# Attention with four-head groups in turn: diagonal score pieces for the row maxima masked in SBUF instead of by products on TensorE

## The chip, the cores and the metric

One Trainium2 chip, one core of it. The metric is the device time of one execution in microseconds (us). The engines are TensorE (PE; its weight loads are shown apart as PEld), VectorE (DVE), ScalarE (ACT), GpSimd (POOL) and SyncE (SP), which here issues DMAs.

## What is computed

One sequence of 2048 tokens with 256 features, f32, goes through two attention layers, each followed by the same mixture of experts (64 experts, the top 8 of each token, and a shared expert). 16 heads of 16 features. Cut to what matters:

```
x = x + attention_a(layernorm(x))      # per head: scores = q k^T, causal, + slope * (j - i), / sqrt(16)
x = x + experts(layernorm(x))
x = x + attention_b(layernorm(x))      # k and v through 64 latent features; scores = q k^T, / sqrt(16), causal
x = x + experts(layernorm(x))
w = softmax(scores); out = (w @ v) @ Wo + bias
```

## The kernel before

**The core of an attention layer.** The projection of a layer writes q and k, each split into a high and a low part, from staging tiles (`part_hi`, `part_lo`) to rows in DRAM (`q_rows`, `k_rows`, line 933). They are loaded back as operands `Qp` and `Kp` (line 913) for one group of four heads at a time: G = 4 groups, two pairs of operand tiles, used in turn. `Kp[0]` is part of the tile `contextT`, and the trace names it so. The queries are cut into 4 blocks of 512 (4 tiles of 128 rows each), so a layer has 16 pieces of work (g, b), called blocks here: group g, queries of block b, and the keys up to and with block b.

A block goes through two passes. In the *maxima* pass PE makes scores with queries on the partitions, one PSUM bank of 512 columns at a time (`max_banks`, three banks in turn, lines 1592 to 1610), and DVE reduces each bank to maxima (`chunk_max`, lines 2055 and 2061). I call one such bank with its reduction a *maximum*; a block has 16 b + 10 of them, a layer 544. After the block's last one DVE forms the negated row maximum (`neg_max`, line 2071), PE transposes it (*turn*, line 1618), DVE splits it (`neg_hi`, `neg_lo`, lines 2081 and 2083), and SP writes it by four DMAs into spare rows of `Qp` (line 947). In the second pass PE makes the transposed scores (*qk*, line 1632, two double banks `exp_banks`), which come out with the maximum subtracted. ACT takes their exp (line 1275) into one of three `probs` tiles. GpSimd sets what lies above the diagonal to zero (`affine_select`, line 1117), and PE multiplies with the values (*pv*, line 1646). ACT copies the sums out (line 1284), PE transposes them (*ctx*, line 1656), and DVE divides (lines 2093, 2097). When a block b has been through all groups, *turn_ctx* (line 1663) and *project* (line 1482) make the attention output.

**The diagonal.** In the maxima pass, the 128 x 128 square on the diagonal is masked on PE itself. After each product that ends on the diagonal, two small bf16 products add -1e30 above it: the identity `ident16` times the constant `cut16` (line 1610). A block has 16 such products, so 32 mask products, in 10 banks.

**The order.** Every engine walks through one list made by `core_plan()` (line 126), a greedy planner with fixed costs. `BLOCKS` (line 44) is the order of the blocks: groups 0, 1, 2 with b rising, then group 3 with b falling.

```
BLOCKS = [(g, b) for g in range(G) for b in (UP if g < G - 1 else DOWN)]
...
diagonal = [(hh, [(0, 1, b), (1, 1, b)]) for hh in range(2)]
diagonal += [(hh, [(p, 0, b), (p, 2, b)]) for p in range(2) for hh in range(2)]
diagonal += [(hh, [(p, 3, b)]) for p in range(2) for hh in range(2)]
```

In these lists an entry (p, r, c) is one product of pair p, query tile r and key block c. The program order counts, per layer, 544 maxima, 320 double banks of scores (qk), 160 units of pv. I call the time from a block's first scores to the next block's first scores a *stage*. Before (0,0)'s first scores there are 18 maxima (the *start*), and from the first scores of (3,2) to the end (the *tail*) there are 22.

Group 0 of a layer is loaded block by block during the projection (line 937), group 1 whole after the row maxima of (0,1), groups 2 and 3 whole later.

Of the kernel before, what the change touches and what calls it, by code (L numbers as in the profile page):

```python
# [7 lines left out]
F32 = mybir.dt.float32  # L8
# [9 lines left out]
P = 128  # L18
# [25 lines left out]
BLOCKS = [(g, b) for g in range(G) for b in (UP if g < G - 1 else DOWN)]  # L44
NP = 3
FILL = 256
NSTAGE, NSTAGE_HEAD = (8, 6), 4
NMAX, NPV = 3, 1
NCHUNK = 6
# [68 lines left out]
def chunk_col(b, r, c):  # L118

    return c + (2 if r == 0 else 3) if c < b else NCHUNK - 1 if r == 0 else 0  # L120


def part_width(b, r, c):
    return P * (r + 1) if c == b else QB


def core_plan():
# [30 lines left out]
    reduced, turned, loaded, scored_group = {}, {}, {0: 0.0, 1: 0.0}, {}  # L158
# [44 lines left out]
    while any(at[k] < len(s) for k, s in enumerate(streams)):  # L203
# [11 lines left out]
        at[k] += 1  # L215
        plan.append(item)
        kind, g = item[0], item[1]
        mode = "halves" if kind in ("max", "qk") else kind
        if kind == "max":
# [3 lines left out]
            for _, _, c in parts:  # L223
                ended[hh] += 60 * (c == b)
            pe = max(ended)
            dve = max(dve, ended[hh] + SIGNAL)
            dve += 152 + QB / 0.96
            max_bank_free[uses % NMAX] = dve + 50
# [4 lines left out]
        elif kind == "turn":  # L233
# [5 lines left out]
            if item[2] == NB - 2 and 1 <= g < G - 1:  # L239
                loaded[g + 1] = max(turned[item[1:]], scored_group.get(g - 1, dve)) + LOAD  # L240
# [21 lines left out]
        elif kind == "qk":  # L262
# [12 lines left out]
            if p == 1 and j == T - 1:  # L275
                scored_group[g] = pe
# [154 lines left out]
def build(nc, A, parts="afbf"):  # L431
# [3 lines left out]
    with ctx:  # L435
# [24 lines left out]
        ident16 = tile("ident16", [P, 2, P], BF16)  # L460
        cut16 = tile("cut16", [P, 2, P], BF16)
# [12 lines left out]
        plain = ExitStack()  # L474
        tile("plain_head", [P, KC, S], F32, plain)
        plain_xT = tile("plain_xT", [P, KC, S], F32, plain)
        plain.close()

        routing = ExitStack()
        tile("routing_head", [P, 2 * KC, S], F32, routing)  # L480
        xn_route = tile("xn_route", [P, T, E], F32, routing)
        row_keys = [tile("row_keys0", [P, HT, NEXP], F32, routing)]
# [3 lines left out]
        pre = ExitStack()  # L486
# [374 lines left out]
        def _(sp):  # L861
# [27 lines left out]
            def attention(kind, layer):  # L889
# [29 lines left out]
                if layer == 0:  # L919
                    sp.wait_ge(const_out, 16 * (2 + 2))  # L920
# [1270 lines left out]
```

## Time and profile before

| | us |
|---|---|
| median of 3 runs | 1990.83 |
| lowest, highest | 1986.38, 1992.35 |
| time of the profiled execution | 1983.89 |
| its span from first to last instruction | 1981.8 |
| core of layer 0 (first maximum to end of project), 59.05 to 542.20 | 483.15 |
| core of layer 1, 1040.66 to 1524.00 | 483.34 |

The two cores are 966 us of the span; the rest is the projections before them and the experts behind each. The profiled execution is one of its own, 0.35% below the median.

### The profile page before, as it was taken

Reading aid. Unit: us, or ns where it says so; the run is one execution under the profiler, and the core shown is the slowest. Engines: PE = TensorE matmul, PEld = TensorE weight load, DVE = VectorE, ACT = ScalarE, POOL = GpSimd, SP = SyncE. Lnnn points to the kernel's source line nnn. Section 1 sums busy time; section 2 is a strip of 40 time slices with the busy share of each in tenths; the row PEclk is TensorE's granted clock in tenths of the full one; section 3 lists DMA queues with packets and bytes.
Section 4 is the critical chain, followed back from the end, with each engine's and each line's share of the span. In section 5 each row is a group of like instructions: output and inputs, shape, how many; then the busy total and the mean of one; then the engine's idle time right before and its main releaser. Section 6 shows DMA issues by size and latency. Waiting matters only on the chain.

```text
span 1981.8 us, 36352 instructions
## 1 busy us (share of the span) xinstructions
PE 1692.8 (85%) x12410; PEld 1049.6 (53%) x12410; DVE 1438.2 (73%) x3081; ACT 1117.0 (56%) x1975; POOL 683.0 (34%) x764
## 2 busy tenths in 40 slices
PE   6899999999778889987788999999997787989910
PEld 5445454445456677774334454544455566777710
DVE  5678989887387855885547889898764778558843
ACT  2255757567456777664233457575563676776710
POOL 6000101001157656445660001010012574664466
PEclk9778989889789989998886789898898888999965
DMA  6540211200075656665853104040002555666643
GB/s 235 172 66 2 44 25 31 37 1 4 10 279 160 192 167 200 204 192 181 238 167 77 28 2 65 2 63 3 1 8 67 231 169 176 200 191 202 207 146 118
DMA packets 127906, 225.96 MB, mean 114 GB/s; under 512 B 15364, under 2 KB 91028, under 8 KB 123444
## 3 DMA queue, kind: packets, MB, share of 16 engines
q1 hardware_dynamic: 103152, 156.49, 26.1%
q0 software_dynamic: 24576, 67.14, 12.6%
q8 instruction: 106, 1.74, 0.4%
q14 instruction: 72, 0.59, 0.1%
HBM read 124.20 MB, written 98.84 MB: 113 GB/s over the span
## 4 chain that ended last, share of the span: by engine, by line
PE 57%; DVE 13%; DMA 10%; issue 7%; POOL 7%; ACT 3%; SPq 1%; DVEq 0%; ACTq 0%; POOLq 0%
PE late_banks L1646 14%; PE late_banks L1604 11%; PE exp_banks L1632 8%; PE exp_banks L1466 6%; PE late_banks L1449 6%; POOL ring_t L1037 4%; DMA ring_t<-token_rows,index_t 3%; DVE chunk_max_t L2055 3%; DVE inter_t L1936 3%; DMA ring_t<-expert_rows,rows_of_t 3%; POOL ring_t L1032 3%; PE late_banks L1482 2%; DMA expert_rows<-outs_t 2%; PE late_banks L1424 2%; PE late_banks L1610 2%
## 5 line engine op out<-in xcount | busy, mean ns | idle before, releaser
L1275 ACT ACTIVATE probs_t<-exp_banks 128x1024 f32<-128x1024 f32 (+3 forms) x640 | 539.0, 896 | 324.0 <-PE exp_banks L1632 321.7
L2055 DVE TENSOR_REDUCE chunk_max_t<-late_banks 128x1 f32<-128x512 f32 (+1 forms) x960 | 601.4, 682 | 97.7 <-PE late_banks L1604 83.7
L1117 POOL TENSOR_SCALAR_AFFINE_SELECT probs_t<-probs_t 128x512 f32<-128x512 f32 x128 | 81.4, 637 | 794.9 <-ACT probs_t L1275 794.9
L1646 PE MATMUL late_banks<-probs_t,values_t 128*32 128x512 f32 (+3 forms) x2560 | 321.0, 576 | 10.7 <-POOL probs_t L1117 9.9
L1037 POOL DMA_INDIRECT ring_t<-expert_rows,rows_of_t x256 | 244.5, 955 | 191.6 <-DVE x_sb_t L1954 131.1
L1449 PE MATMUL late_banks<-tokensT_t,fetched_t 128*128 x2048 | 302.0, 293 | 9.2 <-ACT fetched_t L1186 5.2
L1032 POOL DMA_INDIRECT ring_t<-token_rows,index_t x256 | 251.6, 983 | 136.9 <-PE late_banks L1424 75.8
L1936 DVE TENSOR_TENSOR inter_t<-late_banks,silu_t 64x256 f32<-64x256 f32 x512 | 217.4, 425 | 89.4 <-ACT silu_t L1203 78.7
L1449 PEld LDWEIGHTS late_banks<-tokensT_t,fetched_t 128*128 128x128 f32 x2048 | 258.4, 198 | 39.2 <-issue 20.6
L1604 PE MATMUL late_banks<-contextT_t,Qp_t 50*128 50x512 f32 (+7 forms) x640 | 232.4, 507 | 8.0 <-DVE values_t L2024 2.1
L1466 PE MATMUL exp_banks<-fetched_t,inter_t 64*128 64x128 f32 x2048 | 187.6, 303 | 45.6 <-DVE inter_t L1936 43.9
L1604 PE MATMUL late_banks<-Kp_t,Qp_t 50*128 50x512 f32 (+7 forms) x640 | 214.5, 468 | 2.2 <-DVE chunk_max_t L2055 1.5
L1186 ACT ACTIVATE fetched_t<-weights_t 128x384 f32 x320 | 159.1, 520 | 71.4 <-PE exp_banks L1466 58.4
L1954 DVE SCALAR_TENSOR_TENSOR x_sb_t<-ring_t,row_top_t,x_sb_t 128x256 f32<-128x256 f32 x256 | 122.8, 480 | 100.0 <-DMA ring_t<-expert_rows,rows_of_t 96.0
L1466 PEld LDWEIGHTS exp_banks<-fetched_t,inter_t 64*128 64x128 f32 x2048 | 138.0, 191 | 89.8 <-DVE inter_t L1936 68.7
L1604 PEld LDWEIGHTS late_banks<-contextT_t,Qp_t 50*128 50x128 f32 (+1 forms) x640 | 113.8, 216 | 127.0 <-DVE chunk_max_t L2055 98.0
L1209 ACT ACTIVATE outs_t<-exp_banks 128x512 f32<-128x512 f32 x256 | 150.5, 588 | 41.5 <-PE exp_banks L1466 22.5
L1604 PEld LDWEIGHTS late_banks<-Kp_t,Qp_t 50*128 50x128 f32 (+1 forms) x640 | 103.1, 201 | 131.9 <-DVE chunk_max_t L2055 101.2
L1632 PE MATMUL exp_banks<-Qp_t,contextT_t 52*128 52x512 f32 (+7 forms) x640 | 147.6, 437 | 13.8 <-DMA Qp_t<-neg_lo_t 9.7
L1632 PE MATMUL exp_banks<-Qp_t,Kp_t 52*128 52x512 f32 (+7 forms) x640 | 142.5, 423 | 7.2 <-ACT probs_t L1275 5.0
L1610 PE MATMUL late_banks<-cut_t,ident_t 64*128 64x128 bf16 (+1 forms) x1024 | 126.9, 228 | 0.0
L1926 DVE COPY fetched_t<-weights_t 128x384 f32 x192 | 82.1, 427 | 59.6 <-PE exp_banks L1466 54.0
(225 smaller groups left out, 1861.3 us busy)
## 6 DMA issues: line engine op xcount, KB each, us to landing
expert_rows<-outs_t SPq DMA_DIRECT2D x256, 256.0 KB
weights_t<-in_experts SPq DMA_DIRECT2D x8, 1728.0 KB, 13.5
Qp_t<-q_rows SPq DMA_DIRECT2D x12, 768.0 KB
weights_t<-in_experts SPq DMA_DIRECT2D x4, 2112.0 KB, 10.0
q_rows<-part_hi_t SPq DMA_DIRECT2D x16, 512.0 KB, 3.8
k_rows<-part_hi_t SPq DMA_DIRECT2D x16, 512.0 KB, 4.3
Kp_t<-k_rows SPq DMA_DIRECT2D x8, 768.0 KB
q_rows<-part_lo_t SPq DMA_DIRECT2D x16, 256.0 KB, 5.0
```

Source lines behind the costliest of these rows:

```text
L1032: pool.indirect_dma_start(ring[:, slot, :], None, token_rows[f][:, :], bass.IndirectOffsetOnAxis(ap=index[h][:, n:n + 1], axis=0))\
L1037: pool.indirect_dma_start(ring[:, slot, :], None, expert_rows[f][h][:, :], bass.IndirectOffsetOnAxis(ap=rows_of[:, t, k:k + 1], axis=0))\
L1186: act.activation(fetched[:, n % NFETCH, blk, :], weights[:, bass.ds(fetches[n][blk], EW)], ACT.Copy)\
L1275: act.activation(probs[:, e % NP, 2 * p:2 * p + 2, off:QB], exp_banks[sq % 2][:, :, off:QB], ACT.Exp, scale=D ** -0.5).then_inc(exp_done, 1)
L1449: last = pe.matmul(bank[:, blk * P:(blk + 1) * P], fetched[:, n % NFETCH, blk, k * P:(k + 1) * P], tokensT[:, bass.ds(starts_of[n][blk] + ...
L1466: last = pe.matmul(down_bank(n, side)[:, blk * P:(blk + 1) * P], inter[rows, n % 2, blk * P:(blk + 1) * P], fetched[rows, n % NFETCH, blk, ...
L1604: last = pe.matmul(bank[:, begin:end], Qp[s][rows, p, t * P:(t + 1) * P], Kp[s][rows, p, c * QB:c * QB + end - begin], start=True, stop=c < b)
L1610: last = pe.matmul(bank[:, end - P + a * HALF:end], ident16[rows, a, :], cut16[rows, a, a * HALF:P], start=False, stop=a == 1)
L1632: last = pe.matmul(exp_banks[sq % 2][:, hh, off:QB], Kp[s][rows, p, j * P:(j + 1) * P], Qp[s][rows, p, b * QB + off:(b + 1) * QB], start=T ...
L1646: last = pe.matmul(pv_banks[n % NPV][32 * h:32 * h + 32, off:QB], values[:, j, GH * g + h, :], probs[:, e % NP, h, off:QB], start=(j == 0) ...
L1936: dve.tensor_tensor(inter[side * EI:(side + 1) * EI, n % 2, :], up, silu[0:EI, n % 2, :], ALU.mult)\
L2055: op = dve.tensor_reduce(chunk_max[:, b, p, chunk_row(r), chunk_col(b, r, c)], bank[:, 0:n].rearrange("q (p k) -> q p k", p=len(parts)), A ...
```

## The change

- `BLOCKS` becomes a table: groups 0 and 1 take turns from the start, then 2 and 3 do. The last groups end with (2,0) and (3,0).
- Groups 0 and 1 are both loaded block by block in the projection; two blocks of layer 0 are loaded later (`LATE_LOADS`). `Kp[0]` gets a tile of its own; `contextT` shrinks, and SBUF is laid out anew.
- The mask products are gone: 512 per layer. The four 128 x 128 squares of one head become one bank, a *cut* (four products of 128 columns). ACT copies this bank unmasked to SBUF (`cuts`, four tiles), GpSimd masks it there, and DVE reduces from SBUF. What is left of the diagonal (tiles r = 1, 2, 3 without their square) fills six banks. A block still has 16 b + 10 maxima, four of them cuts.
- Columns per block stay the same, but products in the ten diagonal banks go from 16 to 28: 192 more per layer at line 1604 of before.
- A cut's PSUM bank is given back by ACT's copy; the SBUF tile is given back by DVE's reduction.
- `cuts` lies where staging tiles of the projection were, so ACT waits, before its first instruction of the core, until all writes of `part_hi` and `part_lo` to DRAM have landed.
- `neg_max` reduces 7 chunks per row instead of 6; two loads of expert weights change their place in SP's queue.

```diff
-BLOCKS = [(g, b) for g in range(G) for b in (UP if g < G - 1 else DOWN)]
+BLOCKS = [(0, 0), (1, 0), (0, 1), (1, 1), (0, 2), (0, 3), (1, 2), (1, 3),
+          (2, 3), (2, 2), (3, 3), (3, 2), (2, 1), (3, 1), (2, 0), (3, 0)]
+LATE_LOADS = ({2: (0, 3), 3: (1, 3)}, {})
+NEXT_LOADS = {6: 2, 8: 3}
...
-NCHUNK = 6
+NCHUNK, CUT_COL, NCUT = 7, 3, 4
...
+    cut = [(hh, [(p, r, "cut") for r in sorted(range(TPB), key=chunk_row)]) for p in range(2) for hh in range(2)]
     full = [(hh, [(p, r, c)]) for r in range(TPB) for c in range(b) for p in range(2) for hh in range(2)]
-    diagonal = [(hh, [(0, 1, b), (1, 1, b)]) for hh in range(2)]
-    diagonal += [(hh, [(p, 0, b), (p, 2, b)]) for p in range(2) for hh in range(2)]
-    diagonal += [(hh, [(p, 3, b)]) for p in range(2) for hh in range(2)]
-    return full + diagonal
+    before = [(hh, [(0, 2, b), (1, 2, b)]) for hh in range(2)]
+    before += [(hh, [(p, 1, b), (p, 3, b)]) for p in range(2) for hh in range(2)]
+    items = full + before
+    for i, item in reversed(list(enumerate(cut))):
+        items.insert(1 + i * (len(full + before) // (len(cut) + 1)), item)
+    return items
...
+                    for g in range(2):
+                        if (g, b) not in LATE_LOADS[layer].values():
+                            load_block(g, b)
...
+                    if item in cut_of:
+                        n = layer * CUTS + cut_of[item]
+                        held = cuts[:, n % NCUT, :].rearrange("q (r k) -> q r k", r=TPB)
+                        pool.wait_ge(cut_taken, n + 1)
+                        pool.affine_select(out=held, in_=held, compare_op=ALU.is_ge, fill=VLOW, base=0,
+                                           pattern=[[0, TPB], [-1, P]], channel_multiplier=1).then_inc(cut_made, 1)
...
+                for stage in range(NSTAGE[layer]):
+                    act.wait_ge(part_out[stage], parts_out[layer][stage])
                 for item in plan:
-                    if item[0] == "qk":
+                    if item in cut_of:
+                        n, mu = layer * CUTS + cut_of[item], layer * MU + mu_of[item]
+                        act.wait_ge(max_product, mu + 1)
+                        if n >= NCUT:
+                            act.wait_ge(cut_free, n - NCUT + 1)
+                        act.activation(cuts[:, n % NCUT, :], max_banks[mu % NMAX][:, :], ACT.Copy).then_inc(cut_taken, 1)
...
+                    if item[0] == "cutmax":
...
+                        dve.wait_ge(cut_made, n + 1)
+                        dve.tensor_reduce(chunk_max[:, b, 2 * parts[0][0] + hh, :, CUT_COL],
+                                          cuts[:, n % NCUT, :].rearrange("q (r k) -> q r k", r=TPB), AX.X, ALU.max)\
+                            .then_inc(cut_free, 1)
...
                             last = pe.matmul(bank[:, begin:end], Qp[s][rows, p, t * P:(t + 1) * P],
-                                             Kp[s][rows, p, c * QB:c * QB + end - begin], start=True, stop=c < b)
-                            if c == b:
-
-                                rows = slice(hh * HALF, (hh + 1) * HALF)
-                                for a in range(2):
-                                    last = pe.matmul(bank[:, end - P + a * HALF:end], ident16[rows, a, :],
-                                                     cut16[rows, a, a * HALF:P], start=False, stop=a == 1)
+                                             Kp[s][rows, p, key:key + end - begin], start=True, stop=True)
```

ACT's queue before, from the end of the projection of layer 0 into the core (names: `part_hi` is a staging tile, `probs` the exps).

```order
L1219 ACTIVATE part_hi_t<-exp_banks 128x512 x4
L1219 ACTIVATE part_hi_t<-late_banks 128x512 x2
L1275 ACTIVATE probs_t<-exp_banks 128x1024 x2
L1275 ACTIVATE probs_t<-exp_banks 128x2x384 x2
L1275 ACTIVATE probs_t<-exp_banks 128x2x256 x2
L1275 ACTIVATE probs_t<-exp_banks 128x2x128 x2
L1284 ACTIVATE sums_t<-late_banks 128x512
L1275 ACTIVATE probs_t<-exp_banks 128x1024 x10
L1275 ACTIVATE probs_t<-exp_banks 128x2x384 x2
```

And after, in the same place (`cuts` are the new copies).

```order
L1260 ACTIVATE part_hi_t<-exp_banks 128x512 x4
L1260 ACTIVATE part_hi_t<-late_banks 128x512 x2
L1315 ACTIVATE cuts_t<-late_banks 128x512 x8
L1324 ACTIVATE probs_t<-exp_banks 128x1024 x2
L1324 ACTIVATE probs_t<-exp_banks 128x2x384
L1315 ACTIVATE cuts_t<-late_banks 128x512
L1324 ACTIVATE probs_t<-exp_banks 128x2x384
L1324 ACTIVATE probs_t<-exp_banks 128x2x256 x2
```

Eight copies of cuts, the first two blocks' own, now stand ahead of the first exp, all behind ACT's new wait.

PE's queue at the core's start, before: the last products of (0,0)'s diagonal with their mask products, the turn (L1618), six maxima of the next block, and the first scores (L1632).

```order
L1604 MATMUL late_banks<-contextT_t,Qp_t 128x512
L1610 MATMUL late_banks<-cut_t,ident_t 128x128
L1610 MATMUL late_banks<-cut_t,ident_t 128x64
L1604 MATMUL late_banks<-contextT_t,Qp_t 128x512
L1610 MATMUL late_banks<-cut_t,ident_t 128x128
L1610 MATMUL late_banks<-cut_t,ident_t 128x64
L1604 MATMUL late_banks<-contextT_t,Qp_t 128x512 x2
L1618 MATMUL late_banks<-ident_t,neg_max_t 16x128
L1604 MATMUL late_banks<-contextT_t,Qp_t 128x512 x6
L1632 MATMUL exp_banks<-Qp_t,contextT_t 128x512 x4
L1604 MATMUL late_banks<-contextT_t,Qp_t 128x512 x2
```

After, the last maxima of (0,0), its turn (L1664), then (1,0)'s ten diagonal banks, and the first scores (L1678). A bank that is a cut shows as four products of 128x128; since a 128x384 bank also has one, five stand in a row.

```order
L1656 MATMUL late_banks<-Kp_t,Qp_t 128x128 x4
L1664 MATMUL late_banks<-ident_t,neg_max_t 16x128
L1656 MATMUL late_banks<-Kp_t,Qp_t 128x256 x2
L1656 MATMUL late_banks<-Kp_t,Qp_t 128x128 x5
L1656 MATMUL late_banks<-Kp_t,Qp_t 128x384
L1656 MATMUL late_banks<-Kp_t,Qp_t 128x128 x5
L1656 MATMUL late_banks<-Kp_t,Qp_t 128x384
L1656 MATMUL late_banks<-Kp_t,Qp_t 128x128 x5
L1656 MATMUL late_banks<-Kp_t,Qp_t 128x384
L1656 MATMUL late_banks<-Kp_t,Qp_t 128x128
L1656 MATMUL late_banks<-Kp_t,Qp_t 128x384
L1678 MATMUL exp_banks<-Qp_t,Kp_t 128x512 x4
```

The mask products are gone, a second whole diagonal stands ahead of the first scores, and every second bank in that stretch is a cut, whose bank ACT has to empty.

PE's queue at the end of the layer before: the last scores of (3,0), project (L1482), the last pv (L1646), ctx (L1656), turn_ctx (L1663) and the last project.

```order
L1632 MATMUL exp_banks<-Qp_t,Kp_t 128x256 x4
L1646 MATMUL late_banks<-probs_t,values_t 32x384 x4
L1632 MATMUL exp_banks<-Qp_t,Kp_t 128x128 x2
L1482 MATMUL late_banks<-w_post_t,contextT_t 128x256 x24
L1632 MATMUL exp_banks<-Qp_t,Kp_t 128x128 x2
L1646 MATMUL late_banks<-probs_t,values_t 32x256 x4
L1646 MATMUL late_banks<-probs_t,values_t 32x128 x4
L1656 MATMUL late_banks<-ident_t,sums_t 128x128 x4
L1663 MATMUL late_banks<-ident_t,context_t 128x128 x8
L1482 MATMUL late_banks<-w_post_t,contextT_t 128x256 x24
```

And after, all but the first scores of (3,0), with the last pv and the ctx of (2,0).

```order
L1692 MATMUL late_banks<-probs_t,values_t 32x128 x4
L1678 MATMUL exp_banks<-Qp_t,Kp_t 128x384 x4
L1702 MATMUL late_banks<-ident_t,sums_t 128x128 x4
L1692 MATMUL late_banks<-probs_t,values_t 32x512 x4
L1678 MATMUL exp_banks<-Qp_t,Kp_t 128x256 x4
L1692 MATMUL late_banks<-probs_t,values_t 32x384 x4
L1678 MATMUL exp_banks<-Qp_t,Kp_t 128x128 x4
L1692 MATMUL late_banks<-probs_t,values_t 32x256 x4
L1692 MATMUL late_banks<-probs_t,values_t 32x128 x4
L1702 MATMUL late_banks<-ident_t,sums_t 128x128 x4
L1709 MATMUL late_banks<-ident_t,context_t 128x128 x8
L1531 MATMUL late_banks<-w_post_t,contextT_t 128x256 x24
```

The project of another block that stood between the last block's scores is gone from there: it now stands between those of (2,0), the block ahead.

## Rows read from the trace of the kernel before

**Rows 1.** The page: busy time of each engine, share of the span, instructions
```profile
PE 1692.8 (85%) x12410; PEld 1049.6 (53%) x12410; DVE 1438.2 (73%) x3081; ACT 1117.0 (56%) x1975; POOL 683.0 (34%) x764
```

**Rows 2.** Windows: layer 0 until the tail, its tail, layer 1
```profile
core 0: us, PE busy (x) PEld busy (x) DVE busy (x) ACT busy (x) POOL busy (x), PEclk, DMA share, GB/s
59.05:460.10 401.05, 387.16 (x2733) 185.58 (x2734) 340.04 (x586) 236.15 (x283) 32.45 (x51) 0.86 0.20 38
460.10:542.20 82.10, 71.10 (x551) 41.46 (x548) 39.60 (x90) 45.13 (x61) 12.06 (x19) 0.88 0.02 5
1040.66:1524.00 483.34, 460.09 (x3280) 226.47 (x3280) 379.73 (x675) 282.49 (x345) 44.50 (x70) 0.86 0.15 25
```

**Rows 3.** Windows: the start in layers 0 and 1
```profile
59.05:76.24 17.19, 11.32 (x57) 6.79 (x58) 11.75 (x21) 0.00 (x0) 0.00 (x0) 0.57 0.86 285
1040.66:1054.54 13.88, 11.46 (x57) 6.84 (x57) 11.49 (x21) 0.00 (x0) 0.00 (x0) 0.52 0.47 128
```

**Rows 4.** The page's groups: weight loads of maxima, groups 0 and 2
```profile
L1604 PEld LDWEIGHTS late_banks<-contextT_t,Qp_t 50*128 50x128 f32 (+1 forms) x640 | 113.8, 216 | 127.0 <-DVE chunk_max_t L2055 98.0
```

**Rows 5.** The page's group of mask products; who waited for that line
```profile
L1610 PE MATMUL late_banks<-cut_t,ident_t 64*128 64x128 bf16 (+1 forms) x1024 | 126.9, 228 | 0.0
  DVE chunk_max_t L2061: 12.2, 29
  DVE chunk_max_t L2055: 11.1, 20
```

**Rows 6.** Timeline of DVE: start, length, a run of reductions
```profile
206.87 9.97 DVE L2055 TENSOR_REDUCE chunk_max_t<-late_banks 128x1 f32<-128x512 f32 x16 [0.25 <-PE late_banks L1604]
```

**Rows 7.** Windows: the tail's stages (3,2), (3,1), (3,0)
```profile
460.10:491.90 31.80, 31.46 (x291) 17.81 (x288) 22.96 (x49) 22.52 (x28) 3.90 (x7) 1.00 0.01 2
491.90:512.40 20.50, 18.17 (x130) 8.62 (x126) 6.85 (x18) 14.09 (x19) 3.74 (x6) 0.92 0.05 14
512.40:542.20 29.80, 21.47 (x136) 15.03 (x136) 9.79 (x23) 8.52 (x15) 4.42 (x7) 0.72 0.01 2
```

**Rows 8.** Windows: stages (1,0) and (1,1)
```profile
212.00:219.40 7.40, 7.30 (x68) 3.72 (x65) 6.53 (x13) 5.20 (x8) 1.98 (x4) 1.00 0.01 2
219.40:237.50 18.10, 18.10 (x165) 9.21 (x162) 16.46 (x31) 13.65 (x18) 3.13 (x6) 1.00 0.10 21
```

**Rows 9.** Timeline of SP, layer 0; the chain's piece for a write
```profile
64.86 0.80 SPq L933 DMA_DIRECT2D k_rows<-part_lo_t  x1
...
60.97 7.17 DMA k_rows<-part_lo_t
```

**Rows 10.** Timeline of SP, layer 1: the last part write
```profile
1039.93 0.61 SPq L933 DMA_DIRECT2D k_rows<-part_lo_t  x1
```

**Rows 11.** DMA issues in 24 to 75 us; a window with queues full
```profile
Qp_t<-q_rows SPq DMA_DIRECT2D x8, 192.0 KB
40.00:50.00 10.00, 10.00 (x62) 8.87 (x60) 5.51 (x12) 3.97 (x7) 1.55 (x1) 1.00 1.03 363
```

**Rows 12.** One line each: ns min/median/max, first and last start, forms
```profile
L1284 ACT ACTIVATE sums_t<-late_banks x32: 597/602/617, 87.7 to 1513.5; 128x512 f32<-128x512 f32 x32
L1117 POOL TENSOR_SCALAR_AFFINE_SELECT probs_t<-probs_t x128: 634/636/685, 79.2 to 1511.9; 128x512 f32<-128x512 f32 x128
L1883 DVE TENSOR_REDUCE row_top_t<-equal_t x64: 419/420/422, 633.9 to 1693.7; 128x4 f32<-128x256 f32 x64
L2097 DVE TENSOR_TENSOR context_t<-late_banks,inv_den_t x32: 423/424/425, 90.0 to 1515.7; 128x256 f32<-128x256 f32 x32
```

**Rows 13.** What exp on ACT (line 1275) sat idle for: us, times
```profile
  PE exp_banks L1632: 338.7, 254
```

**Rows 14.** Windows: stages (0,2), (0,3), (2,2)
```profile
128.20:175.00 46.80, 46.10 (x279) 23.23 (x279) 36.74 (x63) 21.30 (x25) 2.54 (x4) 0.72 0.01 1
175.00:212.00 37.00, 36.91 (x267) 16.24 (x267) 31.19 (x55) 28.54 (x32) 2.33 (x4) 0.92 0.01 2
339.40:378.50 39.10, 37.76 (x268) 17.15 (x264) 36.20 (x64) 21.69 (x26) 2.73 (x5) 0.92 0.51 76
```

More of the change, by code:

```diff
@@ L157, in core_plan, with cut_maxima @@
     uses = scored = 0
-    reduced, turned, loaded, scored_group = {}, {}, {0: 0.0, 1: 0.0}, {}
+    reduced, turned, loaded = {}, {}, {0: 0.0, 1: 0.0}
+    waiting = []
+    def cut_maxima(until):
+        nonlocal dve
+        while waiting and (until is None or waiting[0][0] <= until):
+            made, of = waiting.pop(0)
+            plan.append(of)
+            dve = max(dve, made) + 152 + QB / 0.96
     exps, products, summed, contexts_at = {}, {}, {}, {}
@@ L274, in core_plan @@
                 exps[e, p] = pool + 50
-            if p == 1 and j == T - 1:
-                scored_group[g] = pe
+            if p == 1 and g < 2 and (b, j) == (LAST_OF[g], T - 1):
+                loaded[g + 2] = pe + LOAD
         elif kind == "pv":
@@ L507, in build @@
         fill = tile("fill", [S // FILL, FILL], F32R, pre)
-        for i in range(NSTAGE_HEAD, max(NSTAGE)):
-            part_hi.append(tile(f"part_hi{i}", [P, QB], F32R, pre))
-            part_lo.append(tile(f"part_lo{i}", [P, QB], F32R, pre))
+        stages(0, NSTAGE[0], pre)
         pre.close()
@@ L529, in build @@
         inv_den = tile("inv_den", [P, 2, TPB * GH], F32, core)
+        cuts = tile("cuts", [P, NCUT, QB], F32, core)
         core.close()
@@ L756, in build @@
         MU = len(mu_of)
+        cut_of, freed_of = {}, {}
+        for item in mu_of:
+            if is_cut(item):
+                cut_of[item] = len(cut_of)
+            else:
+                freed_of[item] = len(freed_of)
+        MF, CUTS = len(freed_of), len(cut_of)
+        max_items = list(mu_of)
         def cut_no(layer, g, b, j):
@@ L928, in attention @@
                         m = int(name[1])
-                        for part, place_of in zip((part_hi, part_lo), places):
+                        for part, place_of in zip((part_hi[layer], part_lo[layer]), places):
                             to = dst[m * P:(m + 1) * P, place_of, b * QB:(b + 1) * QB]
@@ L1578, in attention @@
                 wait_all_freed(pe, core_unit[layer])
-                pe.wait_ge(ident_ready, 10)
                 pe.wait_ge(values_set, 2 * layer + 2)
                 begun = set()
-                def before(s):
-                    return sum(FRESH_LOADS[i] + (s + 1) * LOADS[i] for i in range(layer))
                 for item in plan:
@@ L2042, in attention @@
                         slot = bn % 2
-                        if bn not in begun:
-                            begun.add(bn)
-                            if bn >= NB:
-                                before = max(n for n in range(bn) if BLOCKS[n % len(BLOCKS)][1] == b)
-                                dve.wait_ge(neg_done, before + 1)
+                        free_chunks(bn, b)
                         bank = max_banks[mu % NMAX]
```

193 lines of the change are left out of this document (110 added, 83 removed).

## The prediction

> **What bounds the kernel now.** I read the page first, then windows over the two cores, then the waits inside one. On the page PE is busy 85% of the span, DVE 73%, ACT 56% [rows 1]. The change touches only the cores, so the windows matter more. Until the tail of layer 0, PE is busy 387.16 of 401.05 us and DVE 340.04 [rows 2]. That looks like PE alone, but the weight loads of the maxima of groups 0 and 2 stood 98.0 us idle for DVE over both layers [rows 4]: PE makes a bank, then waits until one of three banks has been reduced. DVE at its best takes 9.97 / 16 = 0.62 us per reduction [rows 6]; the mean between start and tail is (401.05 - 17.19) / (522 - 18) = 0.762 us per maximum [rows 2, 3]. So PE and DVE share the limit. ACT is not in it: exp sat idle 338.7 us for PE's scores [rows 13]. The tail is different: in its last two stages DVE is busy a third of the time and no maxima are left to fill PE [rows 7].
>
> **The sum, part by part.** A layer's core is start, stages up to (3,2), and tail.
>
> *Middle.* By the program's order 489 maxima now lie ahead of (3,2)'s first scores, 20 of them in the start; 469 are left for the middle, where 504 were. Scores per maximum are the same there (272 double banks with 504 maxima before, 248 with 469 now), so I keep the mean: 469 x 0.762 = 357.2 us, before masks are counted.
>
> *Masks.* 512 products and their weight loads go from each layer. Their busy time is 126.9 us over both layers, and DVE waited 12.2 + 11.1 = 23.3 us for that line [rows 5]. Against this stand 192 more products a layer with weight loads of 0.216 us [rows 4], together 41 us, most of it under DVE's reductions. Lower bound of the gain: 0, when DVE then waits for the products instead. Upper bound: 126.9 / 2 = 63 us a layer, which the waits of PE for DVE exclude, since PE would only wait longer. I take the waits on the line, 11.6 us a layer.
>
> *ACT's copies, GpSimd's masks, DVE from SBUF.* 64 copies a layer like the copy of the sums, 0.602 us, make 38.5 us on ACT; 64 masks like the mask of the exps, 0.636 us, make 40.7 us on GpSimd [rows 12]. I cost both at nothing in the middle: ACT's idle time covers the copies, GpSimd is hardly used there (32.45 us of 401.05 [rows 2]). Without that cover a copy delays the exp behind it, and thereby the bank that PE wants back: up to 38.5 us a layer. DVE's reduction of a cut comes 0.60 + 0.64 = 1.24 us after the product, the time of two other reductions; in the start three stand ahead of the first one from SBUF. A reduction from SBUF: the nearest rows are a reduction 128x256 from SBUF at 420 ns and a product 128x256 from PSUM at 424 ns [rows 12], so no difference, 0. The Trainium skill, "VectorE: DVE Perf Modes", section on the TRN2 errata, gives VectorE 58 cycles plus the elements from SBUF, 120 from PSUM, at 0.96 GHz; by that each of 128 reductions would be an estimated 65 ns shorter, 8.3 us in all, and the time 1972. The rows here don't show that difference.
>
> *Start.* It was 17.19 and 13.88 us [rows 3]. In layer 0 the last write of k's low part was issued at 64.86; the one at 60.97 took 7.17 us to land [rows 9], so this one lands at about 72.1. ACT now begins with cuts, and not before that landing. The second bank of (0,0) is a cut and PE has three banks, so PE makes four banks and stops at the fifth; DVE stops too. Ahead of the last write, three more block loads (group 1) now go through the queues, each four of 192 KB, 2.36 MB in all: 0 us if hidden, 6.5 us at 363 GB/s [rows 11]; I take 4, as the queues were full in the projection. ACT begins at 76.1; 18 more maxima at 0.61 and 1 us for the first chain bring the first scores to 88: start 29 us (25 to 31.5). In layer 1 the last part write is issued at 1039.93, before the core's first maximum at 1040.66 [rows 10]; with 3 us of waiting, 20 x 0.61 + 1 give 16.5 us. The other queue in question is SP's: (0,3) and (1,3) are loaded ahead of the third and fourth block's rows; 1.6 MB is 4 us, while scores for two blocks are at hand; cost 0.
>
> *Tail.* Before, 31.80 + 20.50 + 29.80 = 82.1 us [rows 7]. After, five stages: (3,2) 31.8 as now (27 maxima, 22 before); (2,1) like (3,1) before, 20.5 with PE idle for 2.3, plus 2 us for the 13 maxima that it now holds (0 if all fit, 13 x 0.62 = 8 if none): 22.5; (3,1) with 15 maxima like (1,1) with 24, 18.1; (2,0) like (1,0), 7.4 [rows 8]; (3,0) 29.8 as now, the same chain at the end. Together 109.6, give or take 4 a layer. So the tail takes 27.5 us more while 35 maxima leave the middle and 2 go to the start: 26.7 us less. The new order of blocks is a wash by this sum.
>
> *Sum.* Layer 0: 357.2 + 29 + 109.6 - 11.6 = 484.2, +1.0. Layer 1: 357.2 + 16.5 + 109.6 - 11.6 = 471.7, -11.6. Total -10.6 us. The profiled execution took 1983.89, 6.9 below the median of 1990.83; the sum gives 1973.3 for such a one, and **1980** for the median.
>
> **Rivals.** *B, PE freed.* DVE's best stage is (2,2): 36.20 of 39.10 us, 93% [rows 14]. Its work in the middle is (340.04 - 11.75) / 504 = 0.651 us per maximum [rows 2, 3]; at 92.6% that is 0.704, and 469 make 330 instead of 345.6: another -15.3 a layer, 1950. For it: PE loses more than it gains. Against: (2,2) was as good with its masks.
>
> *C, the gain is half lost.* DVE waits for cuts where it waited for masks. A mean of 0.09 us at each of 64 reductions takes 5.8 a layer: +1, 1992. For it: a chain through two engines takes the place of one.
>
> *D, ACT's copies are in the way; the other side.* In the stages with 32 double banks ACT is busy 28.54 of 37.00 us [rows 14], and 214 of the 469 maxima lie in such stages. A copy that waits behind an exp holds one of three banks; an exp that waits behind a copy holds one of two. Outside the start there are 56 copies a layer. At 0.3 us each, half of a copy, 112 x 0.3 = +34, 2014. From (10.6 + 6) / 112 = 0.15 us a copy it decides for slower.
>
> *E, the clock.* Stage (0,2), mostly maxima, ran at a granted clock of 0.72 (between the levels of 1.2 and 2.4 GHz) and took 46.80 / 58 = 0.807 us per maximum, though PE was busy 46.10 of 46.80; (1,0), dense in scores, was granted 1.00 [rows 8, 14]. If the middle without the masks runs like (0,2), that is 0.045 x 469 = 21 us a layer: +42, 2022. The Trainium skill, "TensorE: Matmul & The Clock Gate", Part 1, speaks against the change here: the slow clock is the default and activity releases it, so products that were cheap on PE may have paid for the clock. By that rule the time is E's; the rows bear it out only in part, since PE was busy at either clock.
>
> **How the numbers follow.** Forecast 0.40, B 0.16, C 0.18, D 0.15, E 0.11. I predict 1980. About 0.3%, 6 us, is what a measurement can tell from no change. Faster: forecast and B, 0.56; same: C, 0.18; slower: D and E, 0.26. The range runs from below B to D, 1940 to 2014; E and the far side of B stay outside. The forecast's own range takes the bounds of the start (-4 to +2.5) and of the tail (8 either way): 1968 to 1991.
>
> **What would show it.** Layer 0: ACT's first copy of a cut at about 76 us, PE and DVE idle before it, the first scores at 88. Layer 1's core about 12 us shorter, layer 0's unchanged. From the first scores of (3,2) to the end 110 us. Almost no waits of DVE for cuts, and of exp for copies. The granted clock over the core near 0.86. I would be wrong if the middle takes less than 0.70 or more than 0.78 us per maximum, if PE waits long for ACT to take a cut, or if the start of layer 0 doesn't wait for the writes.

## The result, and the profile after

| | before | after |
|---|---|---|
| median, us | 1990.65 (10 runs) | 2156.48 (10 runs) |
| lowest, highest | 1978.15, 2000.45 | 2142.96, 2175.62 |
| time of the profiled execution | 1983.89 | 2161.55 |
| core of layer 0 | 483.15 | 580.70 |
| core of layer 1 | 483.34 | 557.70 |

The change makes the kernel slower: ratio 1.0834, 95% interval 1.0801 to 1.0868, 166 us, where I forecast 11 us less. Of the 178 us between the two profiled executions, 97.6 and 74.4 lie in the two cores. Ratios and intervals, here and below, leave out executions in a slower state of the chip, with a lower granted clock, so a ratio can differ a little from that of two medians.

The page of the kernel after: span, busy time, and of the 40 slices the busy tenths of PE and the granted clock (9 is 90% or more).

```profile
span 2159.7 us, 35615 instructions
PE 1782.4 (83%) x11770; PEld 1087.1 (50%) x11770; DVE 1448.0 (67%) x3081; ACT 1187.1 (55%) x2103; POOL 757.5 (35%) x882
...
PE   6489999999887878987977999999988778799930
...
PEclk9577797888698989999986877788777989999965
```

PE has 640 products fewer than in [rows 1] and is busy 90 us longer. The granted clock of the whole run fell from 0.883 to 0.833. With two levels, the time at the slow one is (1 - clock) / 0.5 of the span: 464 us before, 721 after.

Windows of the kernel after: start, middle and tail of layer 0, then the core of layer 1 (columns as in [rows 2]).

```profile
58.70:98.70 40.00, 11.16 (x57) 9.29 (x59) 10.51 (x19) 4.29 (x8) 4.42 (x7) 0.53 0.68 210
98.70:510.80 412.10, 383.79 (x2193) 178.54 (x2192) 308.70 (x525) 240.31 (x302) 54.30 (x87) 0.78 0.12 21
510.80:639.40 128.60, 108.87 (x718) 57.45 (x715) 64.21 (x133) 71.11 (x99) 24.95 (x40) 0.80 0.01 4
1143.10:1700.80 557.70, 504.51 (x2960) 247.43 (x2960) 383.84 (x675) 317.07 (x409) 83.66 (x134) 0.78 0.10 18
```

My terms for layer 0 were 29, 345.6 and 109.6; measured are 40.0, 412.1 and 128.6. The middle took 412.10 / 469 = 0.88 us per maximum, above the 0.78 that I had named as a sign of being wrong. The granted clock of the middle is 0.78; it was 0.86 [rows 2].

What pv (line 1692) sat idle for, in the kernel after: us, times.

```profile
  issue: 117.6, 251
  POOL probs_t L1158: 57.3, 36
  ACT probs_t L1324: 42.3, 42
```

36 times pv waited for GpSimd's mask of the exps, 57.3 us. The group of pv on the page of the kernel before showed 9.9 us of this wait:

```profile
L1646 PE MATMUL late_banks<-probs_t,values_t 128*32 128x512 f32 (+3 forms) x2560 | 321.0, 576 | 10.7 <-POOL probs_t L1117 9.9
```

One such place in the kernel after, on the timelines of GpSimd, ACT and PE (start, length, idle before and releaser):

```profile
366.67 0.64 POOL L1158 TENSOR_SCALAR_AFFINE_SELECT probs_t<-probs_t 128x512 f32<-128x512 f32 x1 [1.06 <-ACT probs_t L1324]
370.54 0.64 POOL L1151 TENSOR_SCALAR_AFFINE_SELECT cuts_t<-cuts_t 128x512 f32<-128x512 f32 x1 [3.24 <-ACT cuts_t L1315]
371.13 0.64 POOL L1158 TENSOR_SCALAR_AFFINE_SELECT probs_t<-probs_t 128x512 f32<-128x512 f32 x1
```

```profile
367.88 0.39 ACT L1324 ACTIVATE probs_t<-exp_banks 128x256 f32<-128x256 f32 x1 [0.99 <-PE exp_banks L1678]
369.80 0.60 ACT L1315 ACTIVATE cuts_t<-late_banks 128x512 f32<-128x512 f32 x1 [1.54 <-PE late_banks L1656]
```

```profile
371.91 0.66 PE L1692 MATMUL late_banks<-probs_t,values_t 128*32 128x128 f32 x8 [2.14 <-POOL probs_t L1158]
```

The last exp of the unit is done at 368.27, and GpSimd idles. But its next instruction is the mask of a cut, which waits for ACT's copy at 369.80, and this for PE's bank. Only then comes the mask of the exps, at 371.13, and pv at 371.91. The code says why: GpSimd issues the exps' mask when it meets the unit's *pv* in the list, and a cut that stands between the scores and the pv gets ahead of it. Before the change little else was in this queue: 64 of the 70 instructions of GpSimd in layer 1's core were masks of exps [rows 2, 12]. The planner costs the mask at the *scores*, so its list holds a wait that it doesn't see.

What the idle time does next, in windows of the kernel after around this place:

```profile
341.00:369.80 28.80, 28.69 (x209) 12.46 (x209) 25.65 (x42) 23.24 (x28) 3.18 (x5) 1.00 0.00 1
369.80:371.80 2.00, 0.00 (x0) 0.00 (x0) 0.75 (x2) 0.60 (x1) 1.22 (x2) 0.97 0.00 0
371.80:388.80 17.00, 16.00 (x63) 7.24 (x63) 10.45 (x19) 7.67 (x9) 0.64 (x1) 0.50 0.68 109
```

PE ran at 1.00, did nothing for 2 us, and was then granted 0.50, the 1.2 GHz level, for 17 us, though it was busy 16.00 of them. DMA transfers ran beside these 17 us (share 0.68). At a second place the clock fell with hardly any DMA (0.01), and behind a third stall it did not fall:

```profile
417.40:419.10 1.70, 0.00 (x1) 0.03 (x2) 0.67 (x1) 0.47 (x2) 1.37 (x3) 1.00 0.00 0
419.10:430.00 10.90, 10.90 (x56) 4.57 (x56) 5.65 (x9) 5.39 (x6) 1.03 (x2) 0.53 0.01 2
1633.30:1635.50 2.20, 0.07 (x4) 0.10 (x8) 1.42 (x3) 0.90 (x2) 2.20 (x4) 1.00 0.00 0
1635.50:1639.70 4.20, 3.96 (x34) 1.73 (x34) 2.89 (x6) 2.43 (x5) 0.43 (x1) 1.00 0.00 0
```

### The profile page after: what moved, and what is told of

It reads as the page before. It is cut to its first block, busy times and chain, and to the rows that moved or that the text cites. A ratio compares the mean times of both kernels' runs of the same rounds, so it can differ in the third digit from the quotient of the medians.

```text
span 2159.7 us, 35615 instructions
## 1 busy us (share of the span) xinstructions
PE 1782.4 (83%) x11770; PEld 1087.1 (50%) x11770; DVE 1448.0 (67%) x3081; ACT 1187.1 (55%) x2103; POOL 757.5 (35%) x882
## 4 chain that ended last, share of the span: by engine, by line
PE 55%; DVE 13%; DMA 10%; POOL 8%; issue 7%; ACT 4%; SPq 1%; DVEq 0%; ACTq 0%; POOLq 0%
PE late_banks L1692 15%; PE late_banks L1656 12%; PE exp_banks L1678 8%; PE late_banks L1498 6%; PE exp_banks L1515 6%; DMA ring_t<-token_rows,index_t 4%; POOL ring_t L1084 4%; DVE chunk_max_t L2114 3%; DMA ring_t<-expert_rows,rows_of_t 3%; PE late_banks L1531 2%; DVE inter_t L1982 2%; POOL ring_t L1079 2%; DMA expert_rows<-outs_t 2%; ACT probs_t L1324 2%; PE late_banks L1473 2%
## 5 line engine op out<-in xcount | busy, mean ns | idle before, releaser
L2114 DVE TENSOR_REDUCE chunk_max_t<-late_banks 128x1 f32<-128x512 f32 (+1 forms) x832 | 533.8, 684 | 197.1 <-PE late_banks L1656 194.2
L1656 PE MATMUL late_banks<-Kp_t,Qp_t 48*128 48x128 f32 (+7 forms) x1664 | 479.2, 458 | 49.5 <-ACT cuts_t L1315 28.5
L1656 PEld LDWEIGHTS late_banks<-Kp_t,Qp_t 50*128 50x128 f32 (+1 forms) x1664 | 279.7, 234 | 352.4 <-DVE chunk_max_t L2114 200.3
L1692 PE MATMUL late_banks<-probs_t,values_t 128*32 128x512 f32 (+3 forms) x2560 | 363.5, 646 | 63.3 <-POOL probs_t L1158 57.3
L1151 POOL TENSOR_SCALAR_AFFINE_SELECT cuts_t<-cuts_t 128x512 f32<-128x512 f32 x128 | 81.2, 636 | 793.1 <-ACT cuts_t L1315 793.1
L1678 PE MATMUL exp_banks<-Qp_t,Kp_t 52*128 52x512 f32 (+7 forms) x1280 | 338.0, 469 | 10.9 <-ACT probs_t L1324 7.0
L1678 PEld LDWEIGHTS exp_banks<-Qp_t,Kp_t 52*128 52x128 f32 (+1 forms) x1280 | 188.5, 226 | 83.1 <-ACT probs_t L1324 49.0
L1315 ACT ACTIVATE cuts_t<-late_banks 128x512 f32<-128x512 f32 x128 | 76.1, 598 | 182.3 <-PE late_banks L1656 146.1
L1692 PEld LDWEIGHTS late_banks<-probs_t,values_t 128*32 128x32 f32 x2560 | 55.8, 117 | 158.3 <-issue 117.6
L1473 PE MATMUL late_banks<-ident_t,ring_t 128*128 128x128 f32 x512 | 98.7, 289 | 33.2 <-DMA ring_t<-token_rows,index_t 28.8
```

The costliest lines, as they stand in the source:

```text
L1656: last = pe.matmul(bank[:, begin:end], Qp[s][rows, p, t * P:(t + 1) * P], Kp[s][rows, p, key:key + end - begin], start=True, stop=True)
L1678: last = pe.matmul(exp_banks[sq % 2][:, hh, off:QB], Kp[s][rows, p, j * P:(j + 1) * P], Qp[s][rows, p, b * QB + off:(b + 1) * QB], start=T ...
L1692: last = pe.matmul(pv_banks[n % NPV][32 * h:32 * h + 32, off:QB], values[:, j, GH * g + h, :], probs[:, e % NP, h, off:QB], start=(j == 0) ...
L2114: op = dve.tensor_reduce(chunk_max[:, b, p, chunk_row(r), chunk_col(b, r, c)], bank[:, 0:n].rearrange("q (p k) -> q p k", p=len(parts)), A ...
```

## The experiments

Theory 1, from the trace after: GpSimd's queue. Theory 2: without the mask products the clock falls (my rival E). Theory 3: the order of blocks. Ratios are to the kernel before, run on the same chip; the clock is that of the profiled execution. Where two runs are compared, "either way" gives the interval of the difference, from the two intervals (root of the sum of their squares).

One thing goes with many of the edits: the planner makes its list anew when the blocks or the cuts change. e3, e4 and e14 have the list of the change, e12, e13 and e15 that of the kernel before, e10 that of e1, and e7 that of e11. The others each have a list of their own, so a comparison between two lists holds the edit and the list together. And where no cut goes through ACT (e2, e5, e7, e11, e13, e16), ACT's wait for the part writes in layer 0 stands later, before its first copy of sums.

| run | blocks | diagonal | median, us | ratio (95%) | clock |
|---|---|---|---|---|---|
| e1_old_order | old | as changed | 2135.11 | 1.0741 (1.0696 to 1.0786) | 0.826 |
| e2_masks_back | new | products on PE | 2030.38 | 1.0232 (1.0186 to 1.0278) | 0.872 |
| e3_pool_early | new | exps' masks early | 2066.65 | 1.0415 (1.0372 to 1.0459) | 0.858 |
| e5_psum | new | cuts unmasked, PSUM | 2021.84 | 1.0170 (1.0129 to 1.0211) | 0.863 |
| e4_warm | new | as changed, PE kept busy | 2161.52 | 1.0870 (1.0817 to 1.0923) | 0.876 |
| e7_one_old | old | one product per cut | 2060.72 | 1.0369 (1.0296 to 1.0441) | 0.869 |
| e10_old_pool | old | exps' masks early | 2029.94 | 1.0228 (1.0176 to 1.0280) | 0.874 |
| e11_psum_old | old | cuts unmasked, PSUM | 2007.07 | 1.0116 (1.0080 to 1.0152) | 0.875 |
| e12_before_no_masks | kernel before | no products | 1972.22 | 0.9935 (0.9912 to 0.9958) | 0.877 |
| e13_masks_old | old | products on PE | 1990.93 | 1.0024 (1.0000 to 1.0049) | 0.880 |
| e14_late_loads | new | as e3, two loads later | 2053.32 | 1.0344 (1.0290 to 1.0397) | 0.865 |
| e15_split | kernel before | as e12, 192 products more | 1974.30 | 0.9897 (0.9857 to 0.9937) | 0.877 |
| e16_cuts_last | old | as e11, cuts together | 2009.73 | 1.0089 (1.0056 to 1.0123) | 0.865 |
| e18_cuts_last_pool | old | as e10, cuts together | 2041.46 | 1.0249 (1.0200 to 1.0298) | 0.859 |

**e1_old_order**

```diff
-BLOCKS = [(0, 0), (1, 0), (0, 1), (1, 1), (0, 2), (0, 3), (1, 2), (1, 3), ...
+BLOCKS = [(g, b) for g in range(G) for b in (UP if g < G - 1 else DOWN)]
+LATE_LOADS = ({0: (1, 0), 1: (1, 1), 2: (1, 2), 3: (1, 3)}, {})
```

> The changed kernel with the old order of blocks (groups 0, 1, 2 rising, 3 falling); cuts still go through ACT and GpSimd; group 1 is loaded block by block behind the projection. Theory 1, the queue: GpSimd issues the mask of a diagonal unit's exps at the place of its pv, behind the mask of a cut, which waits for ACT's copy; pv waits, PE idles, the granted clock falls. Then the order of blocks is not the cause: 2080 to 2160, clock in the core below 0.82. Theory 2, the products: without the mask products PE has too little to do and the clock falls: 2080 to 2160 as well. Theory 3, the order of blocks: about 1990 to 2010, clock near 0.86.

2135 us at a clock of 0.826: the order of blocks is not the main cause. Theories 1 and 2 both allowed this time.

**e2_masks_back**

```diff
-    return item[0] == "max" and bank_items(item[2])[item[3]][1][0][2] == "cut"
+    return False
...
+    diagonal = [(hh, [(0, 1, b), (1, 1, b)]) for hh in range(2)]
...
+                                    last = pe.matmul(bank[:, end - P + a * HALF:end], ident16[of, a, :],
+                                                     cut16[of, a, a * HALF:P], start=False, stop=a == 1)
```

> The new order of blocks with its loads, but the diagonal masked by products on TensorE as before; no cuts, and ACT's wait for the part writes in layer 0 stands before its first copy of sums. Theory 1: about 1985 to 2010 (the tail of 110 us is all that the order costs or gives), clock 0.86. Theory 2: the same. Theory 3: 2100 to 2150, clock below 0.80.

2030: above theory 1's range and far below theory 3's. The order costs something, but not most.

**e3_pool_early**

```diff
-                    elif item[0] == "pv" and item[3] >= TPB * item[2]:
-                        _, g, b, j, _ = item
+                    elif item[0] == "qk" and item[4] == 1 and item[3] >= TPB * item[2]:
+                        _, g, b, j, _, _ = item
```

> The changed kernel with one thing moved: GpSimd issues the mask of a diagonal unit's exps at the place of its last scores in the list, not at the place of its pv, and so ahead of cuts that come between. Theory 1: the waits of pv for the masks of exps shrink from 57 us over both layers to under 20, the clock in the core rises from 0.78 to about 0.84, and the time falls by 60 to 110, to 2050 to 2100. Theories 2 and 3: within 15 us of 2156, clock 0.78.

2067 us, 84 less by the ratios (1.0834 - 1.0415, of 1990), 11 either way, for one line. Pv's idle times and the middle of layer 0 in this run:

```profile
  POOL probs_t L1158: 12.5, 9
  ACT probs_t L1324: 10.4, 27
```

```profile
94.50:482.70 388.20, 373.81 (x2193) 175.15 (x2192) 307.86 (x525) 239.78 (x302) 55.81 (x89) 0.81 0.13 22
```

Both idle times shrank, by 77 us together, and the time at the slow clock by 135 us ((1 - 0.858) / 0.5 x 2065.0 = 586). Theory 1 holds; the clock of about 0.84 that I gave it was reached only in part (0.81 in this middle).

**e5_psum**

```diff
+                        if parts[0][2] == "cut":
+                            op = dve.tensor_reduce(chunk_max[:, b, 2 * parts[0][0] + hh, :, CUT_COL],
+                                                   bank.rearrange("q (r k) -> q r k", r=TPB), AX.X, ALU.max)
```

> The changed kernel without ACT's copies and GpSimd's masks of cuts: DVE reduces each cut from its PSUM bank like any other maximum. It leaves out the masking of the maxima, so a row's maximum may be that of a key above the diagonal; nothing else is left out. No mask products on TensorE. Theory 1: nothing stands ahead of the exps' mask any more: 1970 to 2000, clock 0.86 or higher. Theory 2: the products are still gone, so the clock stays low: 2080 to 2130. Theory 3: 2100 to 2150.

2022: no mask products, and not the 2080 of theory 2. It falls as the main cause. Theory 1's range was 22 us too low; e11 puts 11 of them to the order, 11 either way.

**e4_warm**

```diff
+                        if j >= max(1, TPB * b):
+                            for _ in range(4):
+                                pe.matmul(pv_banks[n % NPV][0:D - 1, QB - P:QB], values[:, 0, 0, D + 1:2 * D],
+                                          ident[:, :], start=False, stop=False)
```

> The changed kernel with work added on TensorE alone: ahead of each pv of a diagonal unit, where it waits for exps and their mask, four products of 15 x 128 that add zero to the bank of the sums. 480 of them, some 0.2 us each: 100 us of added PE work, none of it needed. If idle time at these places is what lets the granted clock fall, the clock in the core rises from 0.78 to above 0.83 and the time falls below 2135 in spite of the added work. If the clock has other causes, the time rises by 30 to 100.

The added products' group (480 products; the trace has two records of each), pv's idle times, and the middle of layer 0:

```profile
L1690 PE MATMUL late_banks<-ident_t,values_t 128*15 128x128 f32 x960 | 129.9, 280 | 0.0
```

```profile
  POOL probs_t L1158: 34.0, 26
  ACT probs_t L1324: 17.1, 22
```

```profile
97.40:519.20 421.80, 398.01 (x2519) 200.01 (x2518) 309.49 (x525) 240.42 (x302) 54.38 (x87) 0.84 0.12 20
```

A half miss. The clock rose as the first theory said, 0.78 to 0.84 here and 0.833 to 0.876 in the run, but the time did not fall: the intervals overlap with the change's. 129.9 us of useless work on PE cost nothing that can be measured. Part of it stands in what was idle time: pv's waits for GpSimd and ACT fell from 99.6 to 51.1 us. That the higher clock paid for the rest is argued, not shown.

**e7_one_old**

```diff
+                        if cut:
+                            pe.matmul(bank[:, :], ident16[:, :], cut16[:, :, :].rearrange("q r k -> q (r k)"),
+                                      start=True, stop=False)
```

> Old order of blocks, banks of cuts, but masked on TensorE: one bf16 product of 512 columns per cut opens the bank (4 per block in the place of 32), the four score products add to it, DVE reduces from PSUM. No ACT copies, no GpSimd masks of cuts. If mask products cost PE as much as their waits showed: 12 us a layer, 1955 to 1975. If they were hidden: within 6 us of the kernel before.

A miss: 2061, 0.0253 above e11, 50 us (16 either way) for 128 products, or 0.39 us each, when they are busy for 60.8 us together:

```profile
L1666 PE MATMUL late_banks<-cut_t,ident_t 128*128 128x512 bf16 x128 | 60.8, 475 | 0.2
```

Here one wide product on all rows isn't cheaper than eight small ones on half of them (13 us for 1024, e12).

**e10_old_pool** is e3's edit and e1's together.

> Old order of blocks, cuts through ACT and GpSimd, with the exps' masks issued by GpSimd at the last scores of a unit. If order of blocks and GpSimd's queue are the two large costs and add up: 2156 less 45 less 90, so 2000 to 2035. If ACT's copies cost by themselves, it stays above 2040.

2030, in the range: in the old order too the queue costs 102 us (1.0741 - 1.0228), 14 either way.

**e11_psum_old** is e5's edit in the old order.

> Old order of blocks; DVE reduces cuts from PSUM without any mask (leaves out the masking of the maxima, as in the run with the new order). Against the kernel before it shows what all mask products cost: 1950 to 1970 if PE was held by them, 1978 to 1990 if they were hidden. Against the run with the new order (2022) it shows the order once more: 30 to 50 us less.

2007: above both ranges. Against e5 the new order costs only 11 us (0.0054), 11 either way, and not 30 to 50. And something costs 23 us against the kernel before, with 640 products fewer on PE and as many instructions on ACT.

**e12_before_no_masks**

```diff
-                                             Kp[s][rows, p, c * QB:c * QB + end - begin], start=True, stop=c < b)
-                            if c == b:
...
+                                             Kp[s][rows, p, c * QB:c * QB + end - begin], start=True, stop=True)
```

> The kernel before with its 1024 mask products left out and nothing else changed: same order on every engine, same banks. It leaves out the masking of the maxima. If the products cost what DVE waited for them (my term): 23 us less, 1955 to 1970. If they were hidden in PE's waits for DVE: within 6 us of the kernel before. If PE was kept at the fast clock by them: 5 to 25 us more, with a lower granted clock in the stages with 32 double banks of scores.

13 us less (0.0065), 5 either way, between the first two expectations. The clock fell from 0.883 to 0.877. With this the products are priced, every queue unchanged, and this is the fastest version of the study but for e15, which can't be told from it. It takes the row maximum over the unmasked square; any shift gives the same softmax, as long as the allowed scores of a row don't lie so far under it that their exps vanish.

**e13_masks_old** is e2's edit in the old order.

> The changed kernel's layout and loads with the old order of blocks and the old masks by products on TensorE; no cuts. What is left of the change is where tiles lie, that group 1 is loaded block by block behind the projection, and where ACT waits for the part writes. Within 10 us of the kernel before, the start of layer 0 some 4 us longer, if the 47 us of the run with the new order and products come from the order itself; 30 us or more above it if they come from loads or layout.

+5 us (0.0024), 5 either way: loads and layout cost little. Against e2 the new order, with the loads that go with it, costs 41 us here (1.0232 - 1.0024), 10 either way.

**e14_late_loads**

```diff
-LATE_LOADS = ({2: (0, 3), 3: (1, 3)}, {})
+LATE_LOADS = ({0: [(1, 1)], 1: [(1, 2)], 2: [(0, 3)], 3: [(1, 3)]}, {})
```

> The changed kernel with GpSimd's masks in the early place (2067 us) and, in layer 0, the loads of (1,1) and (1,2) taken out of the projection and put ahead of the first and second block's row maxima. If SP's queue is what makes the last part writes late, the first copy of a cut starts some 5 to 10 us earlier than at 82 to 87 us, the start shortens from 35 to about 28, and the time is 2055 to 2062. If not, no change.

ACT's first copy in e3, then here:

```profile
82.62 1.08 ACT L1315 ACTIVATE cuts_t<-late_banks 128x512 f32<-128x512 f32 x2 [24.13 <-DMA k_rows<-part_lo_t]
```

```profile
75.26 1.08 ACT L1316 ACTIVATE cuts_t<-late_banks 128x512 f32<-128x512 f32 x2 [16.66 <-DMA k_rows<-part_lo_t]
```

7.4 us earlier, and the start took 27.8 us, both as expected. By the ratios the time is 14 us less (1.0415 - 1.0344), 14 either way: it is the trace that shows the gain.

**e15_split**

```diff
+                            for lo, hi in ([(0, P * r), (P * r, P * r + P)] if c == b and r else [(0, end - begin)]):
+                                last = pe.matmul(bank[:, begin + lo:begin + hi], Qp[s][rows, p, t * P:(t + 1) * P],
```

> The kernel before without mask products (1972 us), with each diagonal product of tiles 1, 2 and 3 cut in two at the diagonal square: 12 more products a block, 192 a layer, as many as the change adds, with the same columns, banks and order on every engine. It leaves out the masking of the maxima. If small products are what makes the run with cut banks from PSUM in the old order (2007) slower than 1972: 1995 to 2010. If their weight loads hide under DVE's reductions, as I priced them: within 6 us of 1972, and the 30 us come from the other order of instructions.

No difference from e12 that the intervals show: the small products are hidden, as I priced them.

**e16_cuts_last** and **e18_cuts_last_pool**

```diff
-    items = full + before
-    for i, item in reversed(list(enumerate(cut))):
-        items.insert(1 + i * (len(full + before) // (len(cut) + 1)), item)
-    return items
+    return full + cut + before
```

> The run with cuts reduced from PSUM in the old order (2007 us), with one list edited: the four cuts stand together behind a block's full banks, as the diagonal does in the kernel before, not spread through the block. It leaves out the masking of the maxima. If the spreading is what costs the 30 us that are left between 2007 and 1974: 1972 to 1988. If it is the banks themselves or the new loads: 2000 or more.

> The change without what the runs showed to cost time: old order of blocks, exps' masks issued early on GpSimd, and the four cuts together behind a block's full banks; ACT copies and GpSimd masks them as in the change. If the costs add: 2030 less 25 to 30, so 1995 to 2010, and still not under the kernel before, since ACT's copies and the late start remain. If the spreading had been there to keep the copies apart, four copies in a row hold the banks: 2030 or more.

Both fall into the second of their ranges: the place of the cuts in a block changes nothing that the intervals show (e16 against e11, e18 against e10). So e18 doesn't show either that the spreading keeps copies apart. From e12 to e11 it is 36 us (0.0181), to e16 31; less the 5 of e13, 26 to 31 us stay unexplained.

## Why the prediction was wrong

Step by step, by the ratios: without the mask products 13 us less (e12); with cuts as banks of their own, in a list planned for them, 36 more (e11); the new order 11 more (e5); the copies and masks of cuts on ACT and GpSimd 49 more (e3); the exps' mask behind those of cuts 84 more (the change). Together that is 166 us, where my sum had -11.

**The step that failed** is "I cost both at nothing in the middle: ACT's idle time covers the copies, GpSimd is hardly used there". Both shares were right and beside the point. GpSimd is idle (busy 54.30 of 412.10 us), but it took its queue in order (370.54 before 371.13 above), and an instruction that waits for ACT stands ahead of one that PE waits for. I named ACT's queue (D) and the clock (E) as rivals, and asked of the moved work how long it takes, not what stands behind it in GpSimd's queue while it waits. That wait is worth 84 us (e3) to 102 us (e10 against e1).

**The clock** adds to it. E named the symptom, not the cause: leaving the products out of the kernel before lowered the clock by 0.006 and still gained time (e12), while 2 us of idle PE at the fast clock were followed by 17 us at the slow one, and with 77 us less of such waits the kernel was 135 us less at the slow level (e3). The Trainium skill, "TensorE: Matmul & The Clock Gate", Part 1, says that activity releases the throttle; the traces agree: work added where pv stood idle raised the granted clock from 0.833 to 0.876 (e4).

**ACT's copies and GpSimd's masks** with the queue mended still cost 22 us in the old order (e10 less e11; 13 either way) and 49 in the new one (e3 less e5; 12 either way). The starts of both layers take 5 of the 22 and 12 of the 49 (layer 0: 35.2 us in e3, 25.9 in e5). For each of the 112 copies outside the starts that leaves 0.15 to 0.33 us: D's price of 0.3 in the new order, and in the old one just the 0.15 from which D decides. That the copies themselves take this time is not shown. Leaving them out also changes the list, and in the kernel after PE's products waited 28.5 us for them, in 3 waits, of which the longest, 26.6 us, lies in layer 0's start. B and C did not come. DVE's waits for cuts in the kernel after:

```profile
  POOL cuts_t L1151: 0.5, 2
```

**The masks** were 23 us in my sum; they are 13 (e12). Right in sign, but mis-sized: I took DVE's waits on the products' line as the gain, and without the products DVE waited as long for the scores. Its largest wait for PE in the kernel before, then in e12:

```profile
DVE chunk_max_t L2055 <- PE late_banks L1604: 83.7, 162, 6.0
DVE chunk_max_t L2049 <- PE late_banks L1604: 104.3, 176, 7.3
```

With the smaller ones it is 107.0 us before ([rows 5] has the others) and 110.7 in e12. This was the case of my lower bound.

**The start of layer 0** was 29 us and is 40.0. The mechanism was as forecast: ACT's first copy waits for the last write to land. SP and the chain in the kernel after:

```profile
67.29 0.32 SPq L954 DMA_DIRECT2D Qp_t<-q_rows  x1
...
71.91 0.29 SPq L957 DMA_DIRECT2D Kp_t<-slope_parts  x1
...
76.50 1.22 SPq L978 DMA_DIRECT2D k_rows<-part_lo_t  x1
```

```profile
58.84 8.38 DMA k_rows<-part_lo_t
76.50 10.04 DMA k_rows<-part_lo_t
```

```profile
87.37 3.23 PE L1656 MATMUL late_banks<-Kp_t,Qp_t 50*128 50x128 f32 x14 [26.62 <-ACT cuts_t L1315]
```

I took 4 us for the three added loads, as bytes through full queues. But SP issues them, six instructions for each. The last two block loads, of which one is new, are 12 instructions from 67.29 to 72.20, ahead of the last eight writes, and the first of them waits for a write that was issued at 58.84 and took 8.38 us to land. The last write was issued at 76.50, not at 64.86 [rows 9], and took 10.04 us to land, not 7.17. Layer 1's start, 16.5 forecast (its terms add up to 16.2), is 15.7.

**The tail** was 109.6 us; it is 107.5 where the queue plays no part (e2), and 109.1 with the queue mended (e3). Right. The other 19 us of the change's tail are the queue's, as e3 shows.

**"The new order of blocks is a wash"** was wrong: +41 us with mask products (e13 to e2); with unmasked cuts +11 (e11 to e5), which the intervals hardly tell from nothing. The mean of 0.762 us per maximum did not carry over. e2's middle takes 372.1 us for 468 maxima, 0.795 each:

```profile
84.50:456.60 372.10, 360.40 (x2376) 164.83 (x2377) 303.79 (x519) 217.42 (x257) 27.40 (x43) 0.84 0.14 23
```

The granted clock is 0.84 here and was 0.86 until the tail of the kernel before [rows 2], so the mean that I carried over held the clock of its own stages. Whether the clock makes the whole difference is not shown.

**DVE from SBUF** was priced at no difference. That is right, here with the same form from both memories:

```profile
L2098 DVE TENSOR_REDUCE chunk_max_t<-cuts_t x128: 666/678/690, 88.9 to 1663.1; 128x4 f32<-128x512 f32 x128
L2120 DVE TENSOR_REDUCE chunk_max_t<-late_banks x128: 671/680/693, 88.3 to 1663.7; 128x4 f32<-128x512 f32 x128
```

678 against 680 ns: the 62 cycles that the Trainium skill, "VectorE: DVE Perf Modes", section on the TRN2 errata, gives between the two don't show.

**What stays open:** why cuts reduced from PSUM cost 26 to 31 us in the old order. It is not the number of products (e15), not the place of the cuts (e16), and only 5 us are loads and layout (e13). Nor is it one place: layer 0's core is 16.8 us longer in e11 than in e12, of which 3.5 lie in the start, 11.3 in the stages of groups 1 and 2 and 3.9 in (3,3), while the tail is 2.5 shorter. What the new list itself costs was not tested.

## What to carry to other kernels

When work moves to an idle engine, write down its queue in order and ask of each instruction that waits what stands behind it and who waits for that. Issue an instruction where its input becomes ready, not where its reader stands. A short stall of PE at the fast clock can cost more than its length, so read the granted clock behind the stall as part of its price.

## What the runs showed of the hardware that I had not expected

Work that nothing needs, 129.9 us on the busiest engine, left the time as it was (1.0870 against 1.0834), while the granted clock rose from 0.833 to 0.876. And a bf16 product of 128 rows by 512 columns, which is busy 0.475 us, cost 0.39 us of the kernel's time each in e7, more than the eight half-height products that it took the place of cost together (13 us for 1024, so 0.10 us for eight).
